# Three of layer 1's seven block products as split f32r matmuls, a single buffer of diagonal blocks, and the last outputs shared by two engines

### What is the reference?

```python
e = stack([tbl_f[ids[:, f]] for f in range(40)], axis=1)     # x0: (1024, 40, 16)
x = e
for k in (k0, k1, k2):                                       # (128, 40 or 128, 40)
    x = einsum('bhd,bmd,ohm->bod', x, e, k)                  # (1024, 128, 16)
    outputs.append(sum(x, axis=-1))                          # z1, z2, z3: (1024, 128)
h = concatenate([z1, z2, z3, dense_ctx], axis=1)             # (1024, 400)
h = maximum(h @ W_top1 + b_top1, 0)                          # 512
h = maximum(h @ W_top2 + b_top2, 0)                          # 256
y = h @ W_top3                                               # (1024, 1)
```

### What does the change do?

In all groups from the second tile on, blocks 2, 4 and 6 of layer 1 are no longer one f32 matmul each. ScalarE copies the product to f32r (`prodH`), VectorE subtracts that from the product (`prodL`), and PE does three f32r matmuls with the weights' halves `wS`, made once at the start. The steps of the blocks and of what follows them move. `eBlk` has one buffer, cleared in a smaller memset; a group's blocks are loaded in the group's own time, after the previous group's last `make_G` and before that group's first. The last piece of the dense layers is written as `dense_end`: the part with `z2` stands before the wait for `z3`, VectorE does three of the seven outputs, and layer 2 of the dense part takes each `h1` as it comes. Six idle matmuls stand ahead of the last `make_G`.

```diff
-BLOCK_AT = [2, 5, 8, 15, 18, 25, 28]
-X_HIGH, X_LOW, SUM_Z1 = 34, 36, 38
+SPLIT = (2, 4, 6)
+EARLY = GROUPS
+ROUND_AT = [5, 15, 25]
+REST_AT = [9, 19, 29]
+BLOCK_AT = [2, 8, 13, 18, 23, 28, 33]
+X_HIGH, X_LOW, SUM_Z1 = 35, 37, 39
...
-X_HIGH_LATE, X_LOW_LATE, SUM_Z1_LATE = 36, 37, 38
+X_HIGH_LATE, X_LOW_LATE, SUM_Z1_LATE, AHEAD_LATE = 36, 37, 38, 39
...
-        eBlk = sb("eBlk", [128, 2, CHUNKS, CHUNK_B, GM], align=LINE)
+        eBlk = sb("eBlk", [128, CHUNKS, CHUNK_B, GM], align=LINE)
...
             def load_blocks(T, g):
...
-                sp.wait_ge(eT_ready, S + 1)
+                if due(S):
+                    sp.wait_ge(g_ps, CHUNKS * S)
+                else:
+                    sp.wait_ge(eT_ready, 1)
...
             def group(T, g, load, blocks):
+                first = is_tile(T, 0) and g == 1
+                if first:
+                    load_blocks(T, g)
                 if load:
                     store_rows(T, g + 2)
                     load_e(T, g + 2)
                     load_rep(T, g + 2)
-                    load_shifts(T, g + 2, 0, 4)
-                if blocks:
-                    load_blocks(T, g + 1)
+                    load_shifts(T, g + 2, 0, 3)
+                if blocks and not first:
+                    load_blocks(T, g)
                 if load:
-                    load_shifts(T, g + 2, 4, BLOCKS)
+                    load_shifts(T, g + 2, 3, BLOCKS)
...
+            def product_rest(T, g, k):
+                T, g = group_at(T, g)
+                S = T * GROUPS + g
+                dve.wait_ge(prod_high, len(SPLIT) * (S - EARLY) + k + 1)
+                dve.tensor_tensor(prodL[:, :], prod[:, SPLIT[k], :], prodH[:, :].bitcast(f32),
+                                  ALU.subtract).then_inc(prod_rest, 1)
...
+            w = PIECES[-1][1] - PIECES[-1][0]
+            dve.wait_ge(tail_in, 96)
+            for k in (1, 3, 5):
+                dve.wait_ge(mlp_ps, BESIDE + k + 1)
+                to, bias = (h1[:, k, 0:w], b1[:, k:k + 1]) if k < 4 else (
+                    h2[:, k - 4, 0:w], b2[:, k - 4:k - 3])
+                dve.tensor_scalar(to, tail_bank(BESIDE + k), bias, 0.0, ALU.add,
+                                  ALU.max).then_inc(mlp_dve, 1)
...
+            def round_product(T, g, k):
+                T, g = group_at(T, g)
+                S = T * GROUPS + g
+                n = len(SPLIT) * (S - EARLY) + k
+                act.wait_ge(prod_ready, BLOCKS * S + SPLIT[k] + 1)
+                if due(n):
+                    act.wait_ge(prod_used, BLOCKS * (S if k else S - 1) + SPLIT[k - 1] + 1)
+                act.activation(prodH[:, :], prod[:, SPLIT[k], :], ACT.Copy).then_inc(prod_high, 1)
...
-                pe.matmul(pX1[:, :], w0[:, j, :], prod[:, j, :], start=j == 0,
-                          stop=j == BLOCKS - 1).then_inc(prod_used, 1)
+                if j in SPLIT and not is_early(T, g):
+                    k = SPLIT.index(j)
+                    if isinstance(T, int) and S == EARLY:
+                        pe.wait_ge(wS_ready, 1)
+                    pe.wait_ge(prod_rest, len(SPLIT) * (S - EARLY) + k + 1)
+                    pe.matmul(pX1[:, :], wS[:, k, 0, :], prodH[:, :], start=False, stop=False)
+                    pe.matmul(pX1[:, :], wS[:, k, 1, :], prodH[:, :], start=False, stop=False)
+                    pe.matmul(pX1[:, :], wS[:, k, 0, :], prodL[:, :], start=False,
+                              stop=j == BLOCKS - 1).then_inc(prod_used, 1)
+                else:
+                    pe.matmul(pX1[:, :], w0[:, j, :], prod[:, j, :], start=j == 0,
+                              stop=j == BLOCKS - 1).then_inc(prod_used, 1)
...
+            def dense_end():
+                b = slice(*PIECES[-1])
+                w = PIECES[-1][1] - PIECES[-1][0]
+                pe.wait_ge(z2_ready, TILES)
+                for k in range(4):
+                    pe.matmul(tail_bank(BESIDE + k), w1[:, 1, k * 128:(k + 1) * 128], z2[:, b],
+                              start=False, stop=False)
+                pe.wait_ge(z3_ready, TILES)
+                for k in range(4):
+                    pe.matmul(tail_bank(BESIDE + k), w1[:, 2, k * 128:(k + 1) * 128], z3[:, b],
+                              start=False, stop=True).then_inc(mlp_ps, 1)
+                for i in range(4):
+                    if i % 2:
+                        pe.wait_ge(mlp_dve, i // 2 + 1)
+                    else:
+                        pe.wait_ge(mlp_act, BESIDE + i // 2 + 1)
+                    for k in range(2):
+                        a = pe.matmul(tail_bank(BESIDE + 4 + k), w2[:, i, k * 128:(k + 1) * 128],
+                                      h1[:, i, 0:w], start=i == 0, stop=i == 3)
+                        if i == 3:
+                            a.then_inc(mlp_ps, 1)
...
```

More of the change, by code:

```diff
@@ L77 @@
 DENSE_FIRST = 4
-LATE = 2
+LATE, IDLE = 2, 6
 DENSE_AT = ([5 * n for n in range(DENSE_FIRST)]
@@ L120, in build @@
         dense, w1d = wide[:, 0:B], wide[:, B:B + 512]
+        wS = sb("wS", [PR, len(SPLIT), 2, H], f32r, align=LINE)
+        prodH = sb("prodH", [PR, NG], f32r, align=LINE)
+        prodL = sb("prodL", [PR, NG], f32r, align=LINE)
         eT = sb("eT", [128, 2, CHUNKS, M])
@@ L174, in build @@
         prod_used = sem("prod_used")
+        wS_high = sem("wS_high")
+        wS_ready = sem("wS_ready")
+        prod_high = sem("prod_high")
+        prod_rest = sem("prod_rest")
         xH_ready = sem("xH_ready")
@@ L190, in build @@
         mlp_act = sem("mlp_act")
+        mlp_dve = sem("mlp_dve")
         stored = sem("stored")
@@ L219, in all_tiles @@
             tile(0)
-            with nc.Fori(1, TILES - 1, engines=bass.OrderedEngineSet([eng.engine]), hint_back_edge=True) as t:
+            with nc.Fori(1, TILES - 1, engines=bass.OrderedEngineSet([eng.engine]),
+                         hint_back_edge=True) as t:
                 tile(t)
@@ L228, in is_late, with is_early @@
             return is_tile(T, 0) and g == 0
+        def is_early(T, g):
+            return isinstance(T, int) and T * GROUPS + g < EARLY
         def fills(T, g):
@@ L293, in load_blocks @@
                 S = T * GROUPS + g
-                sp.wait_ge(eT_ready, S + 1)
+                if due(S):
+                    sp.wait_ge(g_ps, CHUNKS * S)
+                else:
+                    sp.wait_ge(eT_ready, 1)
                 for b in range(CHUNK_B):
                     n = slice(b * D, (b + 1) * D)
-                    sp.dma_start(eBlk[n, g % 2, :, b, 0:M], eT[n, g % 2, :, :]
+                    sp.dma_start(eBlk[n, :, b, 0:M], eT[n, g % 2, :, :]
                                  ).then_inc(eBlk_in[g % 2], 16)
             def group(T, g, load, blocks):
+                first = is_tile(T, 0) and g == 1
+                if first:
+                    load_blocks(T, g)
                 if load:
@@ L321, in tile @@
                 for g in range(GROUPS):
-                    group(T, g, not last or g < GROUPS - 2, not last or g < GROUPS - 1)
+                    group(T, g, not last or g < GROUPS - 2, not is_tile(T, 0) or g > 0)
                     if is_tile(T, 0) and g == 0:
@@ L334, in _ @@
             load_shifts(0, 1, 0, BLOCKS)
-            sp.wait_ge(blk_clear, 3)
+            sp.wait_ge(blk_clear, 2)
             load_blocks(0, 0)
@@ L339, in _ @@
             sp.wait_ge(tail_in, 96)
-            sp.wait_ge(mlp_act, OUTPUTS * len(PIECES))
+            sp.wait_ge(mlp_act, BESIDE + 4)
             sp.dma_start(out.rearrange("b one -> one b"), y).then_inc(stored, 16)
@@ L409, in _ @@
         def _(dve):
-            dve.memset(eBlk[:, :, :, :, :], 0.0).then_inc(blk_clear, 1)
+            dve.memset(eBlk[:, :, :, :], 0.0).then_inc(blk_clear, 1)
             dve.wait_ge(w0_in, 32)
@@ L415, in _ @@
             dve.wait_ge(consts_in, 32)
[L416 to L419, removed]
+            dve.tensor_copy(eBlk[:, :, :, M],
+                            mask[:, None, :].to_broadcast([128, CHUNKS, CHUNK_B])
+                            ).then_inc(blk_clear, 1)
             dve.wait_ge(k1_high, 1)
@@ L488, in group @@
                                        lambda j=j: product(T, g + 1, j)))
+                    if not is_early(T, g + 1):
+                        for k in range(len(SPLIT)):
+                            others.append((REST_AT[k], lambda k=k: product_rest(T, g + 1, k)))
                     others.append((X_LOW_LATE if late else X_LOW, lambda: x_low(T, g + 1)))
@@ L491, in group @@
                 if nxt2:
-                    others.append((AHEAD_AT, lambda: product(T, g + 2, 0)))
+                    others.append((AHEAD_LATE if late else AHEAD_AT,
+                                   lambda: product(T, g + 2, 0)))
                 in_steps(bank_work, others)
@@ L503, in _ @@
             sum_z1(0, 0)
+            dve.wait_ge(wS_high, 1)
+            for k, j in enumerate(SPLIT):
+                d = dve.tensor_tensor(wS[:, k, 1, :], w0[:, j, :], wS[:, k, 0, :].bitcast(f32),
```

(50 more changed lines are left out.)

### Where does the old version spend its time?

How to read it: one execution, slowest core, us unless ns; L and a number is a source line. 1 busy time by engine, 2 the same in 40 slices (tenths; PEclk the granted TensorE clock), 3 DMA queues, 4 the chain that set the end, 5 groups by cost and what they waited for, 6 DMA issues and landing times.

```text
span 1320.7 us, 26001 instructions
## 1 busy us (share of the span) xinstructions
PE 1282.3 (97%) x5536; PEld 972.5 (74%) x5536; DVE 1029.8 (78%) x2983; ACT 814.2 (62%) x2806; POOL 994.3 (75%) x867
## 2 busy tenths in 40 slices
PE   1899999999999999999999999999999999999998
PEld 1567777777777777777777777777777777777787
DVE  3688988778888878888887788878788887676563
ACT  2566666666666666666666666666666666655563
POOL 7889888777888878787887778788787877653451
PEclk9999999999999999999999999999999999999999
DMA  6363222222221222122122222212222221210000
GB/s 189 86 193 102 53 59 68 71 67 53 69 65 40 65 71 71 48 68 60 44 68 70 67 51 70 63 41 65 71 71 48 69 59 44 67 48 24 3 1 1
DMA packets 136339, 84.02 MB, mean 64 GB/s; under 512 B 94175, under 2 KB 104671, under 8 KB 135968
## 3 DMA queue, kind: packets, MB, share of 16 engines
q1 hardware_dynamic: 125984, 80.28, 21.1%
q0 software_dynamic: 10240, 2.64, 2.8%
HBM read 76.31 MB, written 3.94 MB: 61 GB/s over the span
## 4 chain that ended last, share of the span: by engine, by line
PE 93%; DVE 3%; issue 1%; DMA 1%; POOL 1%; ACT 0%; SPq 0%; DVEq 0%; POOLq 0%
PE Y L750 22%; PE Y L752 21%; PE Y L751 21%; PE pX L659 14%; PE pG L671 5%; PE pP L683 5%; DVE acc L465 2%; PE pP L728 1%; PE pG L683 1%; POOL rows L347 1%; DVE prod L429 1%; PE pP L723 0%; PE pP L721 0%; PE pP L724 0%; PE pG L647 0%
## 5 line engine op out<-in xcount | busy, mean ns | idle before, releaser
L590 ACT ACTIVATE scaled<-Y,eT 128x128 f32<-128x128 f32 x2560 | 732.2, 371 | 454.3 <-PE Y L752 445.1
L465 DVE SCALAR_TENSOR_TENSOR acc<-Y,eT,acc 128x128 f32<-128x128 f32 x2560 | 702.2, 342 | 238.9 <-PE Y L752 230.6
L750 PE MATMUL Y<-k1H,xH 128*128 128x512 f32 x1280 | 634.8, 496 | 3.8 <-DVE xL L435 1.5
L379 POOL TENSOR_TENSOR acc<-acc,scaled 128x512 f32<-128x512 f32 x384 | 497.4, 1295 | 136.0 <-ACT scaled L590 125.3
L752 PE MATMUL Y<-k1H,xL 128*128 128x512 f32 x1280 | 502.9, 393 | 0.0
L751 PE MATMUL Y<-k1L,xH 128*128 128x512 f32 x1280 | 501.4, 392 | 0.0
L347 POOL DMA_INDIRECT rows<-in_table,idx x300 | 301.5, 1005 | 50.1 <-issue 23.2
L750 PEld LDWEIGHTS Y<-k1H,xH 128*128 128x128 f32 x1280 | 241.4, 189 | 93.9 <-issue 49.1
L751 PEld LDWEIGHTS Y<-k1L,xH 128*128 128x128 f32 x1280 | 242.3, 189 | 86.4 <-issue 51.2
L752 PEld LDWEIGHTS Y<-k1H,xL 128*128 128x128 f32 x1280 | 240.1, 188 | 56.0
L375 POOL TENSOR_TENSOR acc<-scaled 128x512 f32<-128x512 f32 x128 | 165.5, 1293 | 106.0 <-ACT scaled L590 105.3
(11 more groups left out here) (64 smaller groups left out, 274.2 us busy)
## 6 DMA issues: line engine op xcount, KB each, us to landing
prod<-e SPq DMA_DIRECT2D x224, 240.0 KB
eRep<-e SPq DMA_DIRECT2D x32, 240.0 KB
rows<-in_table,idx POOLq DMA_INDIRECT x300
eBlk<-eT SPq DMA_DIRECT2D x256, 10.0 KB
e<-rows SPq DMA_DIRECT2D x192, 20.0 KB
G<-in_k SPq DMA_DIRECT2D x1, 2560.0 KB, 11.1
mixed<-e SPq DMA_DIRECT2D x64, 40.0 KB
k<-in_k SPq DMA_DIRECT2D x1, 2560.0 KB, 9.7
```

Of the source, the lines that this page charges most:

```text
L379: pool.tensor_tensor(total, total, scaled[:, i, :], ALU.add).then_inc(add_done, 1)
L465: dve.scalar_tensor_tensor(total, Y[s % RING][:, q * H:(q + 1) * H], eT[:, g % 2, c, m:m + 1], total, ALU.mult, ALU.add).then_inc(stt_done, 1)
L590: o = act.activation(scaled[:, a, q * H:(q + 1) * H], Y[s % RING][:, q * H:(q + 1) * H], ACT.Copy, scale=eT[:, g % 2, c, m:m + 1])
L750: pe.matmul(y_, xH[:, half, x], k1H[:, w], start=True, stop=False)
```

### What were the times without the change?

| | |
|---|---|
| time, median of 3 | 1324.51 us (1324.34 to 1324.84) |
| the profiled execution | 1322.58 us, span 1320.7 us |
| PE | busy 1282.3 us (97%) |
| DVE (VectorE) | 1029.8 us (78%) |
| POOL (GpSimd) | 994.3 us (75%) |
| ACT (ScalarE) | 814.2 us (62%) |
| granted PE clock | 1.0 |
| PE waiting for the first loads | 26.6 us |
| all PE's other listed waits, added | 9.7 us |
| chain that ended last | PE 93%, DVE 3% |

### What did the forecast say?

PE, busy 97% of the span, was taken to bound the kernel, so work leaving it saves time nearly one for one: 1324.5 - 15.1 (halves) - 1.5 (tail) + 0.6 (start) gives 1308.5 us, range 1304.5 to 1316.

### What happened to the run time?

The edit saved 0.5% of the run time.

| | before | after |
|---|---|---|
| time, median | 1324.34 us (5 runs, 1322.69 to 1324.84) | 1317.51 us (5 runs, 1315.56 to 1317.84) |
| ratio | | 0.995, 95% interval 0.9935 to 0.9964 |
| profiled span | 1320.7 us | 1316.0 us |
| DVE busy | 1029.8 us (78%) | 1154.7 us (88%) |
| PE waiting for VectorE to free a bank (`acc`) | 1.4 us | 8.4 us |

The change is faster by 6.8 us (0.5%). The forecast was a gain of 16.0 us, from 1324.5 to 1308.5 us, and 1317.51 us lies above its range of 1304.5 to 1316.

What follows compares the result with a forecast made beforehand.

Steps and rivals of the forecast that it cites:

- One f32 block costs 0.87 us and three f32r matmuls 0.69 us; 84 times 0.18 us is 15.1 us.: PE's split blocks in 28 groups of three: each saves 0.18 us, 84 times, 15.1 us in all.
- The price is put on engines with room.: VectorE takes 84 subtractions at 0.76 us, 64 us, from 78% to about 84%; ScalarE about 50 us at 62%.
- The share of busy time as a measure of room: VectorE at about 84% of the span and ScalarE at 62% before its added 50 us were taken to have room.
- VectorE's passes could hold a bank for 1 us in each of 28 groups.: Rival, shared with late eBlk loads: 28 us outweigh the gain, time 1336 us; chance of slower 0.06.
- The eBlk loads have some 2 us to spare.: A group's eight eBlk loads take about 5.3 us to issue within ten steps, leaving some 2 us for late landing.
- The tail gives about 1.5 us.: At the end, half of 2.0 us moves into the z3 wait and most of a 0.38 us ScalarE pass is hidden.
- Up to 1 us at the start.: A loss at the start, where group 1's loads stand behind its eBlk loads; 0.6 us entered the sum.
- 0.9 us less for all else: The terms besides the halves: 1.5 us gained in the tail, 0.6 us added in the sum.

### Why was the prediction wrong?

**The main cause.** VectorE's subtraction has two inputs in SBUF, and such an instruction, begun while one of GpSimd's additions runs, makes no visible headway until the addition ends: all 84 subtractions ended 0.55 to 0.56 us after an addition. Priced at 0.76 us like the products, the subtraction took 1.45 us on average and up to 2.39 us. At six places a subtraction of 2.35 to 2.39 us also pushed one of VectorE's products behind it onto the next addition, so that this took 1.78 or 1.79 us and not 0.68, and PE got a PSUM bank about 1.2 us late. At a seventh the subtraction was as long, the product was not caught, and PE lost 0.1 us. With the subtraction left out the kernel took 1309.15 us against 1317.51 us with it: 8.4 us. With a pass of the same size and output but one SBUF input in its place it took 1309.90 us, with two SBUF inputs of another kind 1316.64 us. Of the 8.4 us about 1 us is not the subtraction's but the clock's: two profiles with the same clock, one with the subtraction and one with the one-input pass, differ by 7.3 us (1316.0 against 1308.7 us), which is what the six stops add up to. The Trainium skill, "SBUF — State Buffer", section "Who interferes with whom", states that a VectorE instruction with two SBUF inputs contends with a GpSimd instruction that reads SBUF, and one with a single SBUF input outside certain modes does not. The runs agree: 1.45 us against 0.68 us.

**Step by step.**

- *One f32 block costs 0.87 us and three f32r matmuls 0.69 us; 84 times 0.18 us is 15.1 us.* The mechanism was right and the term a little large. Without VectorE's pass, the kernel with halves took 1309.15 us and the one without them 1322.39 us: 13.2 us, or 0.16 us a block. The chain of waits gives an f32 block 0.86 us and the three halves 0.70 us.
- *"The price is put on engines with room."* This is the step that failed. The sum had no term for VectorE's added work, and the work was priced by the mean of the products, 0.76 us. That mean hid two kinds of products: 192 of 224 took under 0.75 us, and the other 32, each ending 0.55 to 0.56 us after an addition of GpSimd, up to 2.00 us. The new passes went to steps 9, 19 and 29, where each of them met an addition: their shortest took 0.99 us. VectorE went to 88% of the span and not to 84%, and the missing term measured 7.3 to 8.4 us.
- *The share of busy time as a measure of room.* It said little. With two one-input passes in each place VectorE was busy 86% and the time was 1309.16 us; with the subtraction it was 88% and 1317.51 us; with three one-input passes 89% and 1320.28 us. The room is that of one stretch. In the first 24 steps of a tile PE has no layer 3 matmuls between the banks and asks for them faster: steps 15 to 25 took 9.57 us there and 9.98 to 10.00 us in the tile's other groups (kernel without the subtraction). The stops came at step 26, five times in the first group of a tile, and once in the last group of the first tile, which has no layer 3 matmuls at all.
- *VectorE's passes could hold a bank for 1 us in each of 28 groups.* This rival named the right engine and the right wait, but not what lengthens the passes, and spread over all groups it made 28 us. It happened six times in the kernel. The range ended at 1316 us, 7.5 us above the forecast, and so left too little room for it.
- *The eBlk loads have some 2 us to spare.* Right as far as the time goes: PE waited at their use once, 0.5 us, in the last tile.
- *The tail gives about 1.5 us.* The total was right: from the start of the last layer 3 part to the end 13.97 us passed in the profile after, against 15.55 us. The parts were not all so. The wait for `z3` and the 2.0 us behind it (2.48 us together) became 1.79 us, a gain of 0.7 and not 1.0 us; the ScalarE pass left the chain, 0.45 us with its waits; and layer 2 of the dense part went from 2.07 to 1.63 us, which was not forecast.
- *Up to 1 us at the start.* Not settled. The change without the halves took 1322.39 us against 1324.11 us, a gain of 1.7 us by the medians for all that is not the halves, and the interval of that ratio includes none at all.

Forecast were 15.1 us less for the halves and 0.9 us less for all else, and nothing for VectorE. Measured were 13.2 us less, 1.7 us less and 8.4 us more, together 6.5 us less. That this comes near the measured gain of 6.8 us proves nothing, since the terms are differences of the same medians. The direction was forecast rightly; the size was wrong by the missing term.

**What stays open.** Seven subtractions, the one at 512.41 us among them, began 0.5 us before an addition, with a gather of GpSimd running (from 511.94 to 512.90 us), and still ended 0.56 us after the addition. Products that began 0.34 to 0.67 us before an addition with GpSimd idle were never held, so the gather probably held these seven. The gathers' own durations point the same way: 0.96 us without a two-input VectorE instruction beside them, 1.19 us on average and up to 1.51 us with one beside them for over 0.3 us. But products that began when a gather had 0.2 us left were not held, and no run took the gathers away. Nor did a run change GpSimd's additions, or try the subtraction at other steps, where it would miss them.

### What carries over to other kernels?

Before work is handed to VectorE beside a busy GpSimd, count the SBUF inputs of the new instruction: with two of them its price here was the rest of the addition that GpSimd had begun plus 0.55 us, and the place in the order decides it. Then look at the two-input instructions behind it: what the new one pushes onto another addition is paid as well. A mean taken from instructions that sit in a gap of GpSimd's work is not the price at another place; look at the longest one too. And read an engine's room in the stretch where the bottleneck asks fastest, not from its share of the span.

### What did the runs show that was not expected?

The limit is sharp. Holding VectorE for 0.7 or 1.3 us in 84 places changed the time by less than 1 us, a third pass of 0.68 us then cost 11.1 us. The profiles show why it is a step and not a slope: with two passes the product behind them took 0.68 us at the critical place, with three it met an addition and took 1.77 us, in seven groups.

Runs of one kernel differed by some 2 us with the granted clock of PE near the start. The changed kernel took 1315.56 us in the one of its five runs whose mean clock was 1.000, and 1317.39 to 1317.84 us in the four at 0.999. In its profile the clock averaged 0.91 from 40 to 60 us: PE had stood idle for 2.84 us until 50.48 us, waiting for a product, and the next banks' matmuls came 0.43 us apart. From 51.35 to 54.20 us the granted clock was 0.51, which is the lower of its two levels, 1.2 GHz:

```profile
50.48 1.86 PE L740 MATMUL pX<-prod,w 120*128 120x512 f32 x2 [2.84 <-DVE prod L457]
51.35 1.42 PE L856 MATMUL Y<-k1H,xH 128*128 128x512 f32 x1
52.56 0.63 PE L857 MATMUL Y<-k1L,xH 128*128 128x512 f32 x1
52.99 0.63 PE L858 MATMUL Y<-k1H,xL 128*128 128x512 f32 x1
53.41 0.63 PE L856 MATMUL Y<-k1H,xH 128*128 128x512 f32 x1
```

From 54.2 us on they were 0.23 us apart again; against a profile without the slow stretch this cost some 1.4 us. The profile before had an idle time of 2.21 us at the same place and a clock of 1.00 from 40 to 60 us. The kernel without the subtraction had 2.81 us idle and 1.00 too, the one with the one-input pass 2.83 us and 0.91, so what decides it is not shown. It enters the comparison of medians: four of the changed kernel's five runs had the mean clock 0.999, and one of the four without the subtraction.
